# Graph attention with a mixture of experts: a third residual buffer, another drain order, and a reordered expert stage

### What is the reference?

```python
# x (64, 128, 384), adj (64, 128, 128); 12 heads of 32; 4 experts, 2 per graph, hidden 768; all float32
def reference(x, adj, ...):
    x = x + gnn(layernorm(x), adj, Wq, Wk, Wv, bv, Wo, bo)
    return x + ffn(layernorm(x), router_w, router_b, w1, b1, w2, b2, ln_g, ln_b)

def gnn(x, bias, ...):
    q, k, v = x @ Wq.T, x @ Wk.T, x @ Wv.T + bv            # split into 12 heads
    a = einsum('bnhd,bmhd->bhnm', q, k) * 384 ** -0.5 + bias
    a = softmax(where(all(a == 0, -1), -inf, a)); a = nan_to_num(a)
    return einsum('bhnm,bmhd->bnhd', a, v) @ Wo.T + bo

def ffn(x, ...):
    logits = x.mean(axis=1) @ router_w.T + router_b         # one row per graph
    top_v, top_i = top_k(logits, 2); gates = softmax(top_v)
    h = [act_e(x @ w1[e] + b1[e]) for e in range(4)]        # gelu, silu, mish, gelu
    y = sum over the two chosen e of gate_e * (h[e] @ w2[e] + b2[e]) + x
    return layernorm(y) * ln_g + ln_b
```

### What was edited?

- xu has a third buffer of a pair, in the place of memory that was free until one expert's weights are loaded over it. A pair's x is loaded one pair earlier. The load of that expert's weights (1.2 MB) moves from step 57 to step 63, behind the stores of the third buffer.
- In the drain the rounding of graph 61's attended values moves from ScalarE and GpSimd to VectorE, and at step 64 ScalarE normalises graph 61 after it has taken the last probabilities and inverses.
- The routing of the second half is spread over steps 1 to 3 at the ends of half steps; the load that waits for it moves from step 2 to step 3.
- VectorE adds the output biases ahead of finishing the output, and keeps both expert numbers of a graph instead of reading them again.
- TensorE's half step is cut in two (enter: transposes and first layer; leave: second layer), the loop begins between the two, and the number of the second expert is read in leave.

```diff
@@ buffers @@
-        sb("free", [P, 2304], F32, s1)
+        xu = [sb("xu2", [P, 2, 2, D], F32, s1)]
+        sb("free", [P, 768], F32, s1)
...
-        xu = [sb(f"xu{p}", [P, 2, 2, D], F32, s1) for p in range(2)]
+        xu = [sb(f"xu{p}", [P, 2, 2, D], F32, s1) for p in range(2)] + xu
...
+        def third(n):
+            return (n // 2) % 3
+
+        def stored(p):
+            return (PAIRS - p + 2) // 3
@@ sync @@
-                if h % 2 == 1 and 2 <= t < PAIRS:
+                if h % 2 == 1 and 2 <= t + 1 < PAIRS:
                     for g in range(2):
-                        sp.wait_ge(xu_stored[t % 2][g], 16 * (t // 2))
-                    load_residual(t)
+                        reached(sp, xu_stored[(t + 1) % 3][g], 16 * ((t + 1) // 3))
+                    load_residual(t + 1)
...
             def expert_step(b, m, lap):
+                if isinstance(b, int) and b == 3:
+                    sp.wait_ge(routed, 2)
+                    load_xz(3, 3)
                 finish(b, m)
...
-                if isinstance(b, int) and b == 2:
-                    sp.wait_ge(routed, 2)
-                    load_xz(3, 3)
@@ tensor @@
+            def enter(b, k, m, lap):
+                e = choice(b, k) if graph(b, 0) and not (isinstance(b, int) and b == 0) else None
+                if graph(b, -1):
+                    if not last_job(b - 1, k):
+                        transpose_act(b - 1, k)
+                    if last_job(b - 1, k + 1):
+                        transpose_act(b - 1, k + 1)
+                if e is not None:
+                    first_layer(b, k, m, lap, e)
+                if isinstance(b, int) and (b, k) == (1, 0):
+                    transpose_u(B - 1)
+
+            def leave(b, k, m):
+                if graph(b, -1):
+                    e = choice(b - 1, k)
+                    if isinstance(b, int) and b == 1 and k == 0:
+                        pe.wait_ge(w2_loaded, 16 * 6)
+                    second_layer(b - 1, k, m - 1, e)
+                if isinstance(b, int) and (b, k) == (1, 0):
+                    logits(1)
+
             def expert_step(b, m, lap):
                 for k in range(K):
...
+                    enter(b, k, m, lap)
+                    leave(b, k, m)
+
+            LOOPED = B // 2 - 4
+            for b in range(4):
+                expert_step(b, b % 4, b // 4)
+            pe.wait_ge(routed, 2)
+            enter(4, 0, 0, 1)
+            with pe.Fori(0, 2) as i:
+                for j in range(LOOPED):
+                    b = i * LOOPED + 4 + j
+                    leave(b, 0, j % 4)
+                    enter(b, 1, j % 4, i * (B // 8 - 1) + 1 + j // 4)
+                    leave(b, 1, j % 4)
+                    enter(i * LOOPED + 5 + j, 0, (j + 1) % 4, i * (B // 8 - 1) + 1 + (j + 1) // 4)
+            leave(B - 4, 0, 0)
+            enter(B - 4, 1, 0, B // 4 - 1)
+            leave(B - 4, 1, 0)
+            for b in range(B - 3, B + 2):
+                expert_step(b, b % 4, b // 4)
@@ scalar @@
-                if h == FIRST + 2 * PIECES + 4:
-                    load_w1_hi(1)
...
+            def load_under_residuals():
+                for g in range(2):
+                    act.wait_ge(xu_stored[2][g], 16 * stored(2))
+                act.wait_ge(ut_mm, B - 4)
+                load_w1_hi(1)
...
-                if 0 <= h - 2 < B - 2:
+                if 0 <= h - 2 < B - 3:
                     round_o(h - 2)
...
-                        act.wait_ge(xu_stored[0][g], 16 * (B // 4))
+                        act.wait_ge(xu_stored[0][g], 16 * stored(0))
                     activate(0, 0, choice(0, 0))
-                if has(h - 3):
+                if has(h - 3) and h != B:
                     normalise_x1(h - 3)
...
+                if h == B:
+                    take_inverse(h - 1)
+                    normalise_x1(h - 3)
                 if h == B - 1:
+                    load_under_residuals()
                     load_under_scores()
...
-                if has(h - 1):
+                if has(h - 1) and h != B:
                     take_inverse(h - 1)
...
-                    if isinstance(b, int) and (b, k) == (2, 1):
-                        tanh_of_gap(1)
...
+                    if isinstance(b, int) and (b, k) == (3, 0):
+                        tanh_of_gap(1)
@@ vector @@
-                if n >= B - 2:
+                if n >= B - 3:
                     dve.wait_ge(ot_done, n + 1)
...
+                if (b, k) == (2, 0):
                     route_rest()
-                if (b, k) == (2, 0):
+                if (b, k) == (2, 1):
                     route_greatest(1, 1)
                     route_expert(1, 1)
-                if (b, k) == (2, 1):
+                if (b, k) == (3, 0):
                     route_factors()
                     route_gates(1)
...
             def expert_step(b, m, lap):
+                experts = []
                 for k in range(K):
                     if graph(b, 0):
-                        e = choice(b, k)
+                        experts.append(choice(b, k))
...
-                    if k == 1 and graph(b, -2):
-                        finish(b - 2, (m - 2) % 4)
-                    if isinstance(b, int):
-                        route_second_half(b, k)
...
+                    if isinstance(b, int) and (b, k) in ((1, 1), (2, 0)):
+                        if b == 1:
                             dve.wait_ge(b2_loaded, 16)
                         for late in range(K):
-                            if isinstance(b, int) and b in (1, 2):
-                                add_output_bias(b - 1, late, b - 1, 0, choice(b - 1, late))
+                            add_output_bias(b - 1, late, b - 1, 0, choice(b - 1, late))
+                    if k == 1:
                         for late in range(K):
                             if graph(b, 0) and (not isinstance(b, int) or b > 1):
-                                add_output_bias(b, late, m, lap, choice(b, late))
+                                add_output_bias(b, late, m, lap, experts[late])
+                        if graph(b, -2):
+                            finish(b - 2, (m - 2) % 4)
...
                         rest_of_ut(b + 1, (m + 1) % 4, lap + (m + 1) // 4)
+                    if isinstance(b, int):
+                        route_second_half(b, k)
```

More of the change, by code:

```diff
@@ L210, in gnn_moe_kernel @@
         x_loaded = [sem(f"x_loaded{p}") for p in range(2)]
-        xu_loaded = [sem(f"xu_loaded{p}") for p in range(2)]
+        xu_loaded = [sem(f"xu_loaded{p}") for p in range(3)]
         adj_loaded = [sem(f"adj_loaded{p}") for p in range(2)]
-        xu_stored = [[sem(f"xu_stored{p}{g}") for g in range(2)] for p in range(2)]
+        xu_stored = [[sem(f"xu_stored{p}{g}") for g in range(2)] for p in range(3)]
         ut_stored = [sem(f"ut_stored{g}") for g in range(2)]
@@ L333, in load_residual @@
             def load_residual(t):
-                sp.dma_start(xu[t % 2][:, :, 0, :], x[2 * t:2 * t + 2].rearrange("g n d -> n g d")).then_inc(xu_loaded[t % 2], 16)
+                sp.dma_start(xu[t % 3][:, :, 0, :], x[2 * t:2 * t + 2].rearrange("g n d -> n g d")).then_inc(xu_loaded[t % 3], 16)
             def load_adj(t):
@@ L409, in _ @@
                     reached(sp, u_done, n + 1)
-                    sp.dma_start(xu_dram[n], xu[slot(n)][:, n % 2]).then_inc(xu_stored[slot(n)][n % 2], 16)
+                    sp.dma_start(xu_dram[n], xu[third(n)][:, n % 2]).then_inc(xu_stored[third(n)][n % 2], 16)
                     if n < B - 1:
@@ L417, in _ @@
             for g in range(2):
-                for p in range(2):
-                    sp.wait_ge(xu_stored[p][g], 16 * (B // 4))
+                for p in range(3):
+                    sp.wait_ge(xu_stored[p][g], 16 * stored(p))
                 sp.wait_ge(ut_stored[g], 16 * (B // 2 - g))
@@ L585, in transpose_u @@
                 for c in range(DC):
-                    last = nc.tensor.transpose(bank[3][:, c * N:(c + 1) * N], xu[slot(n)][:, n % 2, 1, c * P:(c + 1) * P], ident[:])
+                    last = nc.tensor.transpose(bank[3][:, c * N:(c + 1) * N], xu[third(n)][:, n % 2, 1, c * P:(c + 1) * P], ident[:])
                 last.then_inc(ut_mm, 1)
@@ L709, in expert_step @@
+            def leave(b, k, m):
[6 more added lines that the diff above has]
+                    logits(1)
             def expert_step(b, m, lap):
                 for k in range(K):
-                    ahead = isinstance(b, int) and b == 0
@@ L764, in normalise_x1 @@
             def normalise_x1(n):
-                p, g = slot(n), n % 2
+                p, g = third(n), n % 2
                 reached(act, rs2_ready, n + 1)
@@ L1080, in add_output_bias @@
             def add_output_bias(n):
-                p, g = slot(n), n % 2
-                reached(pool, xu_loaded[p], 16 * (pair(n) // 2 + 1))
+                p, g = third(n), n % 2
+                reached(pool, xu_loaded[p], 16 * (pair(n) // 3 + 1))
```

(29 more changed lines are left out.)

### What did one profiled run look like?

One profiled execution on the slowest core, in us unless ns is written; L12 is line 12 of the kernel. 1 busy time (PEld: TensorE's weight loads), 2 busy tenths in 40 slices (PEclk: granted clock), 3 DMA queues, 4 the chain that ended last, 5 costly groups with the idle time before them and its releaser, 6 DMA issues.

```text
span 1633.9 us, 46196 instructions
## 1 busy us (share of the span) xinstructions
PE 1587.6 (97%) x12720; PEld 1523.8 (93%) x12721; DVE 1210.2 (74%) x3750; ACT 970.6 (59%) x2883; POOL 687.0 (42%) x1106
## 2 busy tenths in 40 slices
PE   7999999999999999779999999999999999999998
PEld 7999999999999999779999999999999999999997
DVE  5788878888788888657766666776777867677776
ACT  6899999989888888663433333443444434344442
POOL 4787888877787777541111111111111111111112
PEclk9999999999999999989999999999999999999999
DMA  6333333344444434662111122121211111211211
GB/s 198 137 116 121 124 111 113 124 149 163 162 147 155 154 123 143 229 258 94 45 59 60 60 60 60 59 60 60 60 59 47 55 60 60 60 59 56 64 45 45
DMA packets 93517, 163.94 MB, mean 100 GB/s; under 512 B 10304, under 2 KB 73792, under 8 KB 92096
## 3 DMA queue, kind: packets, MB, share of 16 engines
q1 hardware_dynamic: 91664, 145.01, 27.2%
q10 hardware_dynamic: 1584, 15.73, 2.6%
HBM read 96.22 MB, written 64.49 MB: 98 GB/s over the span
## 4 chain that ended last, share of the span: by engine, by line
PE 90%; DVE 3%; issue 2%; ACT 2%; DMA 1%; DVEq 1%; POOL 1%; ACTq 0%; POOLq 0%; SPq 0%
PE bank L480 69%; PE bank L554 5%; PE bank L689 5%; PE bank L507 3%; PE bank L577 3%; PE bank L594 2%; PE bank L586 1%; PE bank L563 1%; DMA xu_scratch<-xu 1%; DVE inverse L1413 1%; DVE half_t L1406 1%; DVE inverse L1409 1%; ACT at_hi L974 0%; DVEq L1290 0%; ACT inverse L981 0%
## 5 line engine op out<-in xcount | busy, mean ns | idle before, releaser
L480 PE MATMUL bank<-w_hi,ut_in 128*128 x1536 | 421.7, 342 | 0.4
L480 PE MATMUL bank<-w_both,at_hi 128*128 x1524 | 388.7, 335 | 8.9 <-DVE at_lo L1378 8.9
L761 ACT ACTIVATE prob<-att,heads 128x128 f32<-128x128 f32 x768 | 297.8, 398 | 12.6 <-DVE heads L1142 10.7
L480 PEld LDWEIGHTS bank<-w_both,at_hi 128*128 128x128 f32 x1524 | 274.4, 188 | 13.7 <-issue 13.7
L480 PEld LDWEIGHTS bank<-w_hi,ut_in 128*128 128x128 f32 x1536 | 280.0, 188 | 1.1 <-issue 1.1
L480 PE MATMUL bank<-w_lo,ut_in 128*128 x768 | 257.1, 335 | 0.0
L480 PE MATMUL bank<-w_both,at_lo 128*128 x762 | 255.0, 335 | 0.0
L974 ACT ACTIVATE at_hi<-bank,gate_col 128x384 fp32r<-128x384 f32 x254 | 133.8, 578 | 198.6 <-PE bank L689 196.6
L900 ACT ACTIVATE hid<-hid 128x384 f32<-128x384 f32 x192 | 95.0, 527 | 254.2 <-DVE hid L1299 252.5
L1299 DVE TENSOR_TENSOR hid<-bank,b_wide 128x384 f32<-128x384 f32 x256 | 130.7, 552 | 119.3 <-PE bank L480 112.7
L1378 DVE SCALAR_TENSOR_TENSOR at_lo<-bank,gate_col,at_hi 128x384 fp32r<-128x384 f32 x254 | 144.7, 611 | 95.6 <-ACT at_hi L974 95.3
(11 more groups left out here) (140 smaller groups left out, 3507.5 us busy)
## 6 DMA issues: line engine op xcount, KB each, us to landing
xu_scratch<-xu SPq DMA_DIRECT2D x64, 384.0 KB, 2.3
xz<-xu_scratch SPq DMA_DIRECT2D x64, 384.0 KB, 3.2
x_in<-in_x SPq DMA_DIRECT2D x32, 384.0 KB, 3.4
xu<-in_x SPq DMA_DIRECT2D x32, 384.0 KB, 4.2
ut_scratch<-ut_out SPq DMA_DIRECT2D x64, 192.0 KB, 1.9
ut_in<-ut_scratch SPq DMA_DIRECT2D x64, 192.0 KB, 2.4
out_dram<-xz SPq DMA_DIRECT2D x64, 192.0 KB, 1.9
w_lo<-in_L_ffn_w SPq DMA_DIRECT2D x4, 1152.0 KB, 6.1
```

Of the source, the lines that this page charges most:

```text
L480: last = nc.tensor.matmul(acc, lhs[c][a], rhs[c][b], start=start and n == 0, stop=stop and n == len(terms) - 1)
L761: nc.scalar.activation(prob[g][:, hh, :], att[g][:, head, :], ACT.Exp, bias=neg_max[g][:, head:head + 1], scale=-1.0, accum_out=row_sum[g] ...
```

### What were the times without the change?

| what | value |
|---|---|
| time, median of 3 runs | 1637.24 us (1636.73 to 1639.28) |
| profiled execution, own time | 1636.18 us |
| profiled execution, span | 1633.9 us |
| PE busy | 1587.6 us (97%) |
| PEld busy | 1523.8 us (93%) |
| DVE busy | 1210.2 us (74%) |
| ACT busy | 970.6 us (59%) |
| POOL busy | 687.0 us (42%) |
| granted TensorE clock, mean | 0.995 |

### What did the forecast say?

The prediction took TensorE as nearly always busy, so only idle or slowly clocked time could be won; 8.5 + 3 + 2 + 1 - 3 - 1 = 10.5 took 1637.2 to about 1626.5 us, range 1616 to 1635.

### What happened to the run time?

Run time stayed within half a per cent, down by 0.46%.

The changed kernel took 1630.59 us (median of 5 runs, 1628.54 to 1632.32), the one before, timed beside it, 1637.4 us (1636.73 to 1639.28). The ratio is 0.9954, with a 95% interval of 0.9943 to 0.9966: 6.8 us less by the medians, whose quotient is 0.9958, inside the interval. The profiled execution took 1630.59 us, with a span of 1628.6 us.

The account below looks back on a forecast made before the run.

Parts of the forecast that it names:

- The residual wait: In the drain, PE's single wait for the second norm behind a residual load; a third buffer takes all 8.5 us off.
- 3 us from the clock: Drain after that wait: half-speed PE work cost about 4 us, of which 3 us was counted as coming back.
- 3 us charged for ScalarE waiting on a store: In the drain, ScalarE waits for a residual store before fetching one expert's weights; 3 us charged as loss.
- Routing and kept numbers, 2 and 1 us: Spread routing takes 2 of PE's 3.0 us at_lo wait at the seam; kept expert numbers free VectorE, counted 1.
- The turned loop: TensorE's expert loop: turning it reorders nothing that PE does; no term in the sum.
- The rival of the slow side: Expert stage: second expert number's late read exposes 0.15 us in each of 126 half steps, losing 19 us; slower 0.07.
- 1 us charged to the drain: Store ahead of first activation stays on the chain, normalisation moved back, 1.2 MB of weights land there; 1 us loss.

### Why the direction and the range held, and which steps missed

(A half step is what TensorE does for one of a graph's two experts; the half steps are counted from 0. The figures by stretch are differences of starts in TensorE's timelines, one profile of each of eight kernels: before, changed, and six that undo one part, take over one part or, in one case, only move VectorE's loop. The drain is the end of the attention stage, the seam the place where the expert stage follows it.)

10.5 us less were forecast and 6.8 us came. The main cause of the 6.8 us is the third residual buffer. Added alone to the kernel before, it gave a ratio of 0.9957, against 0.9954 for the whole change. The rest of the change about cancels out: the expert-stage order alone gave 0.9986 (2.3 us less, 0.9976 to 0.9996), the turned TensorE loop alone 1.0016 (2.6 us more, 0.9999 to 1.0032), and putting the drain order back moved nothing. The product of the three is 0.9957 x 0.9986 x 1.0016 = 0.9959. That the forecast came as near as it did is in part luck: two terms of 3 us, one on each side, were both wrong and cancelled.

**The residual wait, counted as 8.5 us.** It was PE's wait for the second norm of graph 59. GpSimd, which works in a fixed order, stood ahead of that norm at the load for graphs 60 and 61, which could go out only when an older store had landed: at 678.32 us, to take 14.0 us while the weights came in. With the third buffer it went out at 650.80 us and took 3.7 us. The step that holds the wait went from 17.3 to 8.8 us in every profile with the buffer. The mechanism and the size in that trace were right. But the wait is not a constant: with two buffers its longest piece was 8.5, 8.9 and 2.8 us in three profiles, as the load took 14.0, 14.9 and 7.9 us among the weights. The timed gain of the buffer alone is 0.43%, 7.0 us, with an interval of 4.4 to 9.8 us that holds the 8.5.

**3 us from the clock.** I counted that PE's work at half speed behind the wait would come back. Nothing came back. The step with the wait took 17.3 us, and 8.8 without it, which is the wait and no more; and from the scores of graph 63 to the first activation transposes it took 28.2 us before and 28.1 after, and 27.8 to 29.0 in all eight profiles, though the clock in it differed (a mean of 0.76 to 1.00 in the 10 us from 700). This stretch goes by ScalarE's exponentials (ScalarE was busy for 8.88 of the 10 us from 690 in the kernel after) and by the store of graph 61 (9.07 us before, 8.75 after), and PE's slow work lay beside them. That is the mistake of counting a slow clock without asking which engine sets the end there.

**3 us charged for ScalarE waiting on a store.** The store had to land first, and that cost nothing. The store of graph 59 went out at 689.95 us and landed after 7.0 us. ScalarE's timeline in the kernel after has the load that stood behind it (ACTq) issued at 698.40, 1.4 us after that landing, while its exponentials ran from 695.20 us without a gap:

```profile
698.30 0.39 ACT L792 ACTIVATE prob<-att,heads 128x128 f32<-128x128 f32 x1
698.40 0.33 ACTq L840 DMA_DIRECT2D w_hi<-w1h_scratch  x1
698.59 0.19 ACT L792 ACTIVATION_READ_ACCUMULATOR prob<-att,heads 128x1 f32 x1
698.68 0.39 ACT L792 ACTIVATE prob<-att,heads 128x128 f32<-128x128 f32 x1
```

This error and the one of the clock cancelled each other.

**Routing and kept numbers, 2 and 1 us.** PE's longest wait for at_lo (the low part of the activations, from VectorE) just behind the seam, 2.2 us, is gone. Waits from 745 to 800 us, before and then after:

```profile
PE bank L480 <- DVE at_lo L1378: 2.2, 1, 2.2
```

```profile
PE bank L488 <- DVE at_lo L1418: 0.9, 1, 0.9
```

Half steps 4 to 11 took 2.9 us less in the changed kernel's trace, and 2.3 us less were timed with this order alone. That the kept numbers gave a part isn't shown. Over the whole stretch from 640 to 800 us the waits for at_lo fell only from 3.0 to 2.7 us, as the one ahead of the first second layer grew from 0.9 to 1.8 us; that is part of the loss between half steps 0 and 1 below.

**The turned loop, counted as nothing because it reorders none of PE's work.** This is the step that failed, a cost put at nothing. In the traces it measured 3.2 us, most of the difference between the 10.5 us forecast and the 6.8 that came. The order of PE's work is the same, but the place where the loop goes back has moved from behind the second layer to between the layers. With the old place the pair of half steps there took 16.1 to 16.9 us in four profiles, with the new one 18.5 to 20.3 in four, where 13.8 would be free of any gap. TensorE's gap was 2.1 to 2.9 us with the old place and 2.8 to 4.8 with the new one, and only with the new one did the clock fall behind it, to a mean of 0.66 to 0.77 over 5 us, so that part of the work ran at the lower of its two levels. The Trainium skill says, in "Runtime: NRT & Kernel Launch", section "Instruction fetch mechanics", that a taken branch whose target is not in the current window forces a DMA fetch before execution can continue. By that rule the gap is a fetch. The traces agree in that seven of the eight profiles name nothing that TensorE waits for at the end of the gap (one names an addition of VectorE that had ended 0.90 us earlier); they don't show the fetch itself, and why the gap is dearer in the new place stays open. One rival, that VectorE goes back at the same moment, was tried and not borne out: with VectorE going back four graphs earlier the pair still took 18.5 us, as it did in another kernel with VectorE's loop untouched (gaps of 2.98 and 2.81 us). The times agree in direction: the turned loop alone cost 0.16% (ratio 1.0016, 0.9999 to 1.0032). The changed kernel with the loop put back came to 0.9944 (0.9927 to 0.9960) for 0.9954, which the intervals alone don't separate, but it took 1626.11 us beside 1628.52 and 1628.54 us of two kernels that kept the turned loop in the same session. So the step cost some 2.5 us by the times; without it the change gives about 9 us (0.56%).

**The rival of the slow side**, that reading the second expert number late costs 0.15 us in each half step, fell: 50 half steps took 345.6 us before, 345.9 after and 345.5 with the turned loop alone.

**1 us charged to the drain** for the later weight load and the order. Half step 0 to 1 took 10.4 us before and 11.0 with the buffer alone, 11.7 in the changed kernel; with a single profile of each this can't be told from their spread (10.7 to 12.2 us in the other five).

What stays open: why TensorE's gap is dearer in the new place, why it differs between 2.8 and 4.8 us with the same loop, and the 1.8 us at the start, which came and went with no part of the change (24.6 to 25.0 us in three profiles, 25.8 to 26.6 in five).

### What carries over to other kernels?

A buffer whose refill waits for its own store costs time when other transfers fill the queues: look for the one load at a seam between stages that is issued behind a landing, and give it one more buffer, so that it goes out earlier. Before crediting a slow-clock stretch, find which engine sets its end; here the slow clock of an engine beside the path gave nothing back. And treat the place where an engine's loop goes back as an instruction of its own: here its price went with where it stood.

### What did the runs show of the hardware?

- A store or load of 384 KB, which lands in 2.3 to 4.3 us in the median, took 7.9 to 15.0 us when SyncE issued it between 667 and 682 us, in all eight profiles, while the weights came in over ScalarE's queue (325 and 396 GB/s in all in the two windows from 670 to 690 us of the kernel after). The Trainium skill says in "DMA: Bandwidth & Descriptors", section "Issuing engines are not separate DMA queues", that transfers started by both run on the same 16 DMA engines and interleave; the traces agree, as those of SyncE slowed while ScalarE's ran.
- A loop that goes back once cost TensorE 2.1 to 4.8 us and VectorE 3.3 to 4.4 us of idle time; VectorE's 4.00 us in the kernel before lay under TensorE's work, TensorE's own gap lay open in all eight profiles.
- A gap of 2.90 us at the old place left the granted clock at 1.00 behind it, one of 2.81 us at the new place was followed by 0.70 over 5 us: the length of the gap alone did not decide it.
- In five of eight profiles TensorE ran its transposes 10 us after the start at about half pace (0.88 us for three of them instead of 0.52), after a wait of 1.26 us, which the others had too (1.26 and 1.27 us). The granted clock in the row from 10 to 15 us read 1.00 all the same, in the kernel after as in the kernel before.
